# Top-16 attention: sums over sixteen values, weights normalised before the transposition, and the product copied out by ScalarE

## The diff under test

- The two groups of eight maxima are now written behind the 77 scores of each row, so that a row has 93 elements (TS). The largest, times -0.25, is made a bias by VectorE, and ScalarE takes the exponential of the 93 elements row by row, eight instructions for a unit, after the second group of maxima. GpSimd's subtraction is gone.
- VectorE sums the sixteen exponentials of each row and takes the reciprocal (top_sums, for unit n-1 in the middle of unit n).
- GpSimd multiplies the mask with the reciprocal, and the result with the exponentials.
- VectorE's normalisation after the product (both parts) is gone; ScalarE copies the product from PSUM (product_out), at step i for pair i // 2 - 2.
- The scores have three buffers where there were two, the mask four.

```diff
+        top_s = [ks_rest[:, i:i + 2, :].rearrange("p h (r s) -> p h r s", s=TS) for i in (0, 2, 14)]
+        top_w = [ks_rest[:, i:i + 2, 0:US // 2].rearrange("p h (r s) -> p h r s", s=S) for i in (4, 6, 8, 10)]
...
                 def top_exp(n):
-                    act.wait_ge(sem("topd"), at("topd", a, b, n // 2, n % 2))
-                    act.activation(top_p[n % 4], top_p[n % 4], ACT.Exp, scale=SCALE).then_inc(sem("tope"), mark("tope", a, b, n // 2, n % 2))
+                    act.wait_ge(sem("topv"), at("topv", a, b, n // 2, n % 2))
...
+                    for r in range(8):
+                        i = act.activation(top_p[n % 4][:, r, :], top_s[n % 3][:, r // 4, r % 4, :], ACT.Exp,
+                                           bias=top_bias[:, n % 4, r:r + 1], scale=SCALE)
+                    i.then_inc(sem("tope"), mark("tope", a, b, n // 2, n % 2))
+
+                def product_out(p):
+
+                    act.wait_ge(sem("pv"), at("pv", a, b, 2 * p + 1))
+                    gn = group_no[(a, b, p)]
+                    act.wait_ge(sem(f"pack{p % 2}"), at(f"pack{p % 2}", *group_key(gn - 2)))
+                    act.activation(onorm[:, (p % 2) * 512:(p % 2) * 512 + 512], sl[2 + 2 * (p % 2)][:, 0:512], ACT.Identity
+                                   ).then_inc(free(("o", a, b, p)), 1)
...
                     for r in range(8):
-                        i = dve.max(v8[:, n % 2, r, :], sc[rows[r]])
-                    i.then_inc(sem("topm"), mark("topm", a, b, p, u))
-                    dve.wait_ge(sem("topm"), at("topm", a, b, p, u))
...
+                        i = dve.max(sc[(*rows[r], slice(S, S + 8))], sc[(*rows[r], slice(0, S))])
+                    linked(i)
+                    dve.tensor_scalar(top_bias[:, n % 4, :].rearrange("p (h r) -> p h r", h=2), sc[:, :, :, S], -SCALE, None, ALU.mult)
...
                     for r in range(8):
-                        i = dve.match_replace(w[rows[r]], v8[:, n % 2, r, :], sc[rows[r]], TOPK_GONE)
+                        i = dve.match_replace(w[(*rows[r], slice(0, S))], sc[(*rows[r], slice(S, S + 8))], sc[(*rows[r], slice(0, S))], TOPK_GONE)
                     linked(i)
+                    if n:
+                        top_sums(n - 1)
...
+                def top_sums(n):
+
+                    dve.wait_ge(sem("tope"), at("tope", a, b, *divmod(n, 2)))
+                    linked(dve.tensor_reduce(top_sum[:, n % 4, :], top_p[n % 4][:, :, S:TS], AX.X, ALU.add))
+                    dve.reciprocal(top_inv[:, n % 4, :], top_sum[:, n % 4, :]).then_inc(sem("topr"), mark("topr", a, b, *divmod(n, 2)))
...
                     side(ahead[i])
+                    if kind == "top":
+                        continue
                     if per == 2 and i >= 4:
                         normalize(p - 2, i % 2)
...
-                        pool.tensor_tensor(top_p[n % 4].rearrange("p (h r s) -> p h r s", h=2, r=4),
-                                           top_s[n % 2].rearrange("p h (r s) -> p h r s", r=4),
-                                           v8[:, n % 2, :, 0:1].rearrange("p (h r) o -> p h r o", h=2).to_broadcast([P, 2, 4, S]), ALU.subtract).then_inc(sem("topd"), mark("topd", a, b, p, u))
...
+                    pool.wait_ge(sem("topw"), at("topw", a, b, *pu))
+                    pool.tensor_scalar(w, w, TOPK_GONE / 2, None, ALU.is_le).then_inc(sem("topk"), mark("topk", a, b, *pu))
+                    pool.wait_ge(sem("topk"), at("topk", a, b, *pu))
+                    pool.wait_ge(sem("topr"), at("topr", a, b, *pu))
+                    pool.tensor_tensor(w, w, inv, ALU.mult).then_inc(sem("topi"), mark("topi", a, b, *pu))
+                    pool.wait_ge(sem("topi"), at("topi", a, b, *pu))
+                    pool.tensor_tensor(p_, w, p_, ALU.mult).then_inc(sem("topp"), mark("topp", a, b, *pu))
```

More of the change, by code:

```diff
@@ L273, in build @@
         xnf = xn[:].rearrange("p a b -> p (a b)")
-        US = 8 * S
+        TS = S + 16
+        US, UT = 8 * S, 8 * TS
         vsf = vs[:].rearrange("p a b c -> p (a b c)")
[L276 to L282, removed]
+        top_p = [vsf[:, 1024 + i * UT:1024 + (i + 1) * UT].rearrange("p (r s) -> p r s", s=TS) for i in range(4)]
+        ks_rest = ks[:].rearrange("p a b -> p (a b)").bitcast(F32).rearrange("p (a n) -> p a n", a=H)[:, :, 128:128 + UT // 2]
+        top_s = [ks_rest[:, i:i + 2, :].rearrange("p h (r s) -> p h r s", s=TS) for i in (0, 2, 14)]
+        top_w = [ks_rest[:, i:i + 2, 0:US // 2].rearrange("p h (r s) -> p h r s", s=S) for i in (4, 6, 8, 10)]
+        top_sum = ks_rest[:, 12, 0:32].rearrange("p (a r) -> p a r", a=4)
+        top_inv = ks_rest[:, 12, 32:64].rearrange("p (a r) -> p a r", a=4)
+        top_bias = ks_rest[:, 13, 0:32].rearrange("p (a r) -> p a r", a=4)
         ksf = ks[:].rearrange("p a b -> p (a b)").bitcast(F32)
@@ L353, in free, with group_key, normalized @@
             return sem(f"free{where(key)[0]}")
+        def group_key(n):
+            return next(k for k, v in group_no.items() if v == n)
+        def normalized(eng, a, b, p):
+            if ATT[a]["kind"] == "top":
+                emptied(eng, ("o", a, b, p))
+            else:
+                eng.wait_ge(sem("on"), at("on", a, b, p))
         def tmp32_of(i, b, c):
@@ L694, in scores @@
                     if kind == "top":
-                        src = top_p[(2 * p + qh) % 4].rearrange("p (j q s) -> p j q s", j=2, q=4)
+                        src = top_p[(2 * p + qh) % 4]
                         for j in range(2):
@@ L698, in scores @@
                                 lo = j * 512 + t4 * P
-                                mm = pe.transpose(sl[k][0:S, lo:lo + P], src[:, j, t4, :], identf[:, :])
+                                mm = pe.transpose(sl[k][0:S, lo:lo + P], src[:, 4 * j + t4, 0:S], identf[:, :])
                     elif kind == "win":
@@ L1013, in top_side @@
                         n = 2 * p + u
[L1014 to L1019, removed]
+                        if n >= 3 or b:
+                            act.wait_ge(sem("topw"), at("topw", a, *((b, *divmod(n - 3, 2)) if n >= 3 else (b - 1, *divmod((15, 13, 14)[n], 2)))))
+                        src = filled(act, ("p1", a, b, p, u)).rearrange("p (j n) -> p j n", j=2)[:, :, 0:4 * S]
+                        act.activation(top_s[n % 3][:, :, :, 0:S], src.rearrange("p j (r s) -> p j r s", s=S), ACT.Identity
                                        ).then_inc(free(("p1", a, b, p, u)), 1)
@@ L1024, in top_exp @@
                 def top_exp(n):
-                    act.wait_ge(sem("topd"), at("topd", a, b, n // 2, n % 2))
-                    act.activation(top_p[n % 4], top_p[n % 4], ACT.Exp, scale=SCALE).then_inc(sem("tope"), mark("tope", a, b, n // 2, n % 2))
+                    act.wait_ge(sem("topv"), at("topv", a, b, n // 2, n % 2))
+                    if n == 0 and b == 0:
+                        act.wait_ge(sem("pv"), at("pv", *call_before(a, b), len(steps_of("win")) - 1))
+                    for r in range(8):
[8 more added lines that the diff above has]
+                                   ).then_inc(free(("o", a, b, p)), 1)
                 if kind == "top":
@@ L1043, in attn @@
                             top_exp(2 * HP - 1)
+                        if i >= 4 and i % 2 == 0:
+                            product_out(i // 2 - 2)
                     else:
                         act.activation(pr[0:nk, n % RP, :], src[0:nk, :], ACT.Exp, scale=SCALE).then_inc(free(("s", a, b, i)), 1)
+                if kind == "top":
+                    for p in (HP - 2, HP - 1):
+                        product_out(p)
             def mlp(m, b, lowering):
@@ L1055, in mlp @@
                         dve_done = calls_before_mlp(m)
-                        act.wait_ge(sem("on"), at("on", *dve_done, HP - 1))
+                        normalized(act, *dve_done, HP - 1)
                     for j in range(4 if m == "m1" else 8):
@@ L1349, in keep_top @@
                     n = 2 * p + u
-                    sc, w = top_s[n % 2], top_w[n % 2]
+                    sc, w = top_s[n % 3], top_w[n % 4]
                     emptied(dve, ("p1", a, b, p, u))
[L1352 to L1355, removed]
+                    rows = [(slice(None), r // 4, r % 4) for r in range(8)]
@@ L1356, in keep_top @@
                     for r in range(8):
-                        i = dve.max(v8[:, n % 2, r, :], sc[rows[r]])
-                    i.then_inc(sem("topm"), mark("topm", a, b, p, u))
-                    dve.wait_ge(sem("topm"), at("topm", a, b, p, u))
-                    if n >= 2:
-                        dve.wait_ge(sem("topp"), at("topp", a, b, (n - 2) // 2, n % 2))
+                        i = dve.max(sc[(*rows[r], slice(S, S + 8))], sc[(*rows[r], slice(0, S))])
+                    linked(i)
@@ L1362, in keep_top @@
+                    dve.tensor_scalar(top_bias[:, n % 4, :].rearrange("p (h r) -> p h r", h=2), sc[:, :, :, S], -SCALE, None, ALU.mult)
+                    if n >= 4:
```

(35 more changed lines are left out.)

## The computation

```python
def _topk_cross_attn(h, ctx, w_q, b_q, w_kv, b_kv, w_co, b_co):
    ...
    scores = jnp.einsum('bqhd,bkhd->bhqk', q, k) / jnp.sqrt(jnp.float32(D)).astype(h.dtype)
    top_s, top_i = jax.lax.top_k(scores, TOPK)      # TOPK = 16 of Lc = 77
    attn = jax.nn.softmax(top_s, axis=-1)
    v_bh = jnp.transpose(v, (0, 2, 1, 3))
    vg = jnp.take_along_axis(v_bh[:, :, None, :, :], top_i[..., None], axis=3)
    o = jnp.einsum('bhqk,bhqkd->bqhd', attn, vg).reshape(B, L, C)
    return o @ w_co + b_co
```

## The kernel as it stood

| | us |
|---|---|
| median of 3 executions | 1848.65 |
| lowest, highest | 1846.01, 1852.78 |
| the profiled execution's own time | 1848.23 |
| span of that execution | 1846.4 |
| busy in the span: TensorE, VectorE, ScalarE, GpSimd | 1340.2, 1250.7, 679.2, 526.3 |

### Profiler output for the unedited kernel

The page is one execution under the profiler, slowest core; times in us unless marked ns, Lnnn a source line. Parts: engine busy times, 40 slices in busy tenths (PEclk is TensorE's granted clock), DMA queues, the critical chain, the costliest instruction groups (busy, mean ns, idle before and its releaser), DMA issues. The chain is left out here.

```text
span 1846.4 us, 25586 instructions
## 1 busy us (share of the span) xinstructions
PE 1340.2 (73%) x9181; PEld 705.9 (38%) x9181; DVE 1250.7 (68%) x3124; ACT 679.2 (37%) x820; POOL 526.3 (29%) x388
## 2 busy tenths in 40 slices
PE   2586857778677786779875664545547998999996
PEld 2432611112211123325554443323324556655565
DVE  8567399883888857665547567996996874434443
ACT  0243126666066672245413241322332211334431
POOL 6344035001030013332307453763762700000000
PEclk9765869999689996759986866557558999899998
DMA  5422601000500003411043613003003200000000
GB/s 175 118 61 52 140 9 58 7 5 24 99 4 7 7 7 84 95 24 30 1 101 80 141 22 72 1 13 68 1 10 123 69 0 13 1 1 12 12 12 12
DMA packets 57855, 81.73 MB, mean 44 GB/s; under 512 B 18557, under 2 KB 29058, under 8 KB 57474
## 3 DMA queue, kind: packets, MB, share of 16 engines
q1 hardware_dynamic: 43906, 55.09, 12.1%
q10 hardware_dynamic: 10272, 13.47, 4.3%
q0 software_dynamic: 3552, 11.54, 2.1%
HBM read 52.05 MB, written 17.25 MB: 38 GB/s over the span
## 5 line engine op out<-in xcount | busy, mean ns | idle before, releaser
L1045 ACT ACTIVATE area<-psum 128x1024 f32<-128x1024 f32 (+1 forms) x352 | 346.2, 1028 | 367.5 <-PE psum L711 308.4
L1328 DVE TENSOR_REDUCE mhalves<-psum 128x2 f16<-128x1024 f32 x256 | 306.8, 1224 | 36.9 <-PE psum L657 31.1
L738 PE MATMUL psum<-area,vs 128*32 128x512 f32 (+1 forms) x1408 | 231.6, 738 | 10.1 <-ACT area L1045 5.5
L711 PE MATMUL psum<-qs,ks 49*128 49x512 f16 (+1 forms) x640 | 138.7, 445 | 67.3 <-DVE mhalves L1328 25.0
L1664 POOL TENSOR_SCALAR vare<-mv 128x8 f32<-128x8 f32 x16 | 3.9, 246 | 579.7 <-DVE mv L1281 579.7
L657 PE MATMUL psum<-ks,qs 49*128 49x512 f16 x512 | 108.1, 422 | 73.5 <-ACT area L1045 49.0
L518 PE MATMUL psum<-ht,wm 128*128 128x512 f16 x576 | 129.6, 386 | 14.3 <-ACT area L1069 8.4
L699 PE MATMUL psum<-identf,vs 128*77 128x128 f32 x256 | 63.7, 429 | 97.6 <-POOL vs L1728 97.6
L711 PEld LDWEIGHTS psum<-qs,ks 49*128 49x128 f16 (+1 forms) x640 | 31.9, 104 | 260.5 <-issue 113.0
L1700 POOL MEMSET qs<- 1x4096 uint32 x10 | 35.0, 3502 | 327.9 <-PE psum L711 310.5
L1330 DVE TENSOR_REDUCE m<-psum 128x8 f16<-128x616 f32 (+1 forms) x96 | 88.3, 936 | 49.8 <-PE psum L665 48.8
(11 more groups left out here) (209 smaller groups left out, 2443.6 us busy)
## 6 DMA issues: line engine op xcount, KB each, us to landing
scratch<-area SPq DMA_DIRECT2D x28, 512.0 KB, 5.7
ht<-onorm SPq DMA_DIRECT2D x288, 32.0 KB, 2.0
qs<-scratch SPq DMA_DIRECT2D x60, 128.0 KB, 4.3
qs<-scratch ACTq DMA_DIRECT2D x60, 128.0 KB, 4.3
ks<-scratch SPq DMA_DIRECT2D x24, 128.0 KB, 4.1
ks<-scratch ACTq DMA_DIRECT2D x24, 128.0 KB, 7.3
stage<-in_L_xcond_w_m_dram POOLq DMA_DIRECT2D x12, 256.0 KB, 3.1
stage<-in_L_xcond_e_w_dram POOLq DMA_DIRECT2D x12, 256.0 KB, 3.1
```

The source lines that it names most:

```text
L711: mm = pe.matmul(sl[k][0:nk, j * 512:(j + 1) * 512], ks[lo:lo + HALF, 2 * p + j, at_:at_ + nk], qs[lo:lo + HALF, p, qh * 512:(qh + 1) * 51 ...
L738: mm = pe.matmul(o[32 * c:32 * c + 32, :], vs[0:nk, vt, 2 * p + j, :], e[qh][0:nk, j, :], start=(kt == 0), stop=(kind != "self" or kt == T ...
L1045: act.activation(pr[0:nk, n % RP, :], src[0:nk, :], ACT.Exp, scale=SCALE).then_inc(free(("s", a, b, i)), 1)
L1328: dve.tensor_reduce(mhalves[:, p % 2, n, :, t:t + 1], src, AX.X, ALU.max, negate=True).then_inc(free(("p1", a, b, p, u)), 1)
```

## Expected

VectorE, busy 19.48 of 20 us, was taken to bound the layer. Its stretch grows 1.3 us in each of two batches, the tail stays even: +2.6 us, less a little for earlier packing, giving 1850 us, range 1841 to 1858.

## Timing with the edit

The edit hardly moved the run time (+0.37%).

| | kernel before | changed kernel |
|---|---|---|
| median, us (11 executions each) | 1851.31 | 1859.08 |
| lowest to highest, us | 1846.01 to 1858.79 | 1851.72 to 1864.07 |
| ratio, 95% interval | | 1.0037, 1.002 to 1.0053 |
| span of the profiled execution, us | 1846.4 | 1849.9 |
| busy: TensorE, VectorE, ScalarE, GpSimd, us | 1340.2, 1250.7, 679.2, 526.3 | 1339.3, 1238.3, 734.0, 527.9 |

The change makes the kernel slower by 0.2 to 0.53%, some 7 us. VectorE is busy 12 us less and the end is later all the same. The two spans differ by 3.5 us only: executions of one kernel scatter over 12 us, and the profiled ones are single ones. Outside of the changed layer the profiled execution of the changed kernel was 4.8 us shorter than that of the kernel before, inside it 8.2 us longer. So the layer is measured inside each trace, from VectorE's first maxima of a batch on.

What follows compares the result with a forecast made beforehand.

Steps and rivals of the forecast that it cites:

- the three small VectorE instructions added to each unit: In every unit on VectorE: bias, sum of 128 elements and reciprocal cost 0.58 us together, 9.3 us a batch.
- The slower case: Small dependent VectorE instructions cost 0.3 us or more, plus ScalarE waits: 1.1 us a unit, 1868 us; over 0.5% slower: 0.09.
- a growth of 1.3 us: The VectorE stretch of a batch's units grows by some 1.3 us: 9.3 us added, 8.0 us removed.
- The prediction's way to a faster end: The three added VectorE instructions cost only 0.3 us together, giving 1843 us; chance of over 0.5% faster: 0.12.
- VectorE bounds the layer: In the layer VectorE is busy 19.48 of 20 us, GpSimd only 12.80.
- Removing about 35 us of its work: Normalisation leaves VectorE, about 35 us over 16 head pairs, but most of it never delayed a unit.
- 8.0 us a batch between the units: Before unit 15 ends, VectorE has done only four normalisation parts 0 and three parts 1: 8.0 us a batch.
- ScalarE's exponentials: Eight rows of 93 take ScalarE 2.8 us; with copies about 5 us of a 6.6 us unit: no new stall.
- GpSimd's unit: GpSimd's work for each unit stays near 4.5 us.
- The tail: Behind the last unit: GpSimd multiplication up to 1.48 us added, 2.1 us VectorE work lost, 0.65 us ScalarE copy added: even.

## Review

### Why the prediction was wrong, and where it was right

The forecast was 1850 us, no change, in a range of 1841 to 1858. The kernel measured 1859.08 us, at a ratio of 1.0037 (1.002 to 1.0053).

**The main cause of the outcome.** The changed kernel has VectorE multiply the 8 maxima of each unit by a constant. This instruction usually takes 0.17 us, but the first one of each batch took 4.38 us: it starts 0.14 us after a GpSimd addition of 2048 elements (in each partition) that lasts 4.49 us, and ends with it. VectorE bounds the stage, so both 4.2 us are on the path. The layer grew by 8.2 us in the traces; the hold is 8.4 us, and all the rest sums to about zero. With the addition moved behind the sixteen units, and nothing else touched, every one of these multiplications took 0.17 us and the kernel 1849.76 us (ratio 0.9985, 0.9971 to 0.9999). With two such multiplications, whose output nothing reads, put into the kernel before, they took 4.38 us each and the kernel 1859.71 us (ratio 1.0042, 1.0025 to 1.0059).

**The step that failed** is the price of the three small VectorE instructions added to each unit (bias, sum, reciprocal): "I put the three at 0.58 us together", the same for every unit. The reading behind it was a reciprocal of 16 elements, 0.25 us. In a usual unit the three cost less than that, 0.47 us, but one of them could be held by another engine. The sum had no term for it; measured, it is 4.2 us a batch, 8.4 us in all. The slower case that the prediction warned of did not have it either: it blamed instruction overhead and ScalarE's late exponentials. Without the hold, the 16 units of a batch took 102.6 us where they had taken 103.2: 7.1 us of small instructions came in and 7.8 of normalisation went out, so that a gain of 0.6 us stood where a growth of 1.3 us was forecast. With the hold of 4.2 us they took 106.8. (The prediction's way to a faster end adds up to 1842.2 us by its own terms, 1848.65 - 2 x 3.2, and not to 1843.)

**It could have been read from the trace of the kernel before.** There an instruction of the same kind on VectorE, on 4 elements and far ahead of this layer, showed this by its line and in the timeline:

```profile
L1226 DVE TENSOR_SCALAR modc<-modc x7: 169/171/4478, 41.3 to 224.4; 128x4 f32<-128x4 f32 x7
```

```profile
41.27 4.50 POOL L1689 TENSOR_TENSOR x<-x,obias 128x2048 f32<-128x2048 f32 x1 [2.84 <-issue]
41.32 4.48 DVE L1226 TENSOR_SCALAR modc<-modc 128x4 f32<-128x4 f32 x1
```

And at the start of the layer the GpSimd addition stood right where the new instruction went, over the first unit's maxima and replacements, which it did not hold:

```profile
1281.52 1.21 DVE L1357 MAX8 ks<-ks 128x8 f32<-128x77 f32 x8
1281.83 0.72 POOL L1685 TENSOR_TENSOR gbias<-obias,gates 128x256 f32<-128x256 f32 x1 [3.00 <-issue]
1282.63 4.50 POOL L1689 TENSOR_TENSOR x<-x,gbias 128x2048 f32<-128x2048 f32 x1
1284.55 1.22 DVE L1368 MAX8 ks<-ks 128x8 f32<-128x77 f32 x8
```

The Trainium skill has the rule on its page "SBUF — State Buffer", section "Who interferes with whom": VectorE and GpSimd share a pair of SBUF ports, a tensor_scalar can enter the mode that takes it, and whichever of the two issues first holds it for its whole instruction. The multiplication of 4.38 us beside the addition of 4.49 us agrees. By the same section of the Trainium skill, a VectorE instruction with at most one SBUF input and outside these modes does not contend with GpSimd. The reciprocal's 0.20 us inside the same addition would agree, if a reciprocal stays outside these modes, which the section does not say. No run here looks at the ports themselves.

**What was right.** VectorE bounds the layer before and after (19.48 and 19.55 of 20 us). Removing about 35 us of its work bought almost nothing, because the greater part stood behind the last unit: the prediction counted 8.0 us a batch between the units, and 7.8 were measured. ScalarE's exponentials were no stall in the units: eight took 2.21 us, estimated at 2.8. GpSimd's unit is 1.75 + 1.22 + 1.49 = 4.46 us, where about 4.5 was forecast.

**The tail was half right.** The prediction called it even in both batches: one more GpSimd multiplication behind the last unit, against VectorE's normalisation replaced by a shorter ScalarE copy. In batch 0 it grew by 1.3 us. There the path runs through GpSimd's extra multiplication (1.22 us) to TensorE's product, behind which the next transpositions stand in TensorE's order. VectorE's normalisation was never on that path, so that removing it gave nothing back; without GpSimd's multiplication this stretch went from 10.3 to 9.0 us, the length it had before. In batch 1 TensorE waits for the packed product. Where TensorE's product of the last pair took 3.6 us, this wait ended 16.3 us after the last unit in the kernel before, 16.1 us with the addition moved and 14.8 us without the multiplication. So the multiplication costs 1.3 us there too, but with the ScalarE copy in place of the normalisation 1.5 us come back, and the forecast of an even tail holds. The whole tail of batch 1 came out at -0.2 us, with 0.2 us lost to TensorE's product at a slightly lower granted clock (0.54 against 0.57). Over both batches that is +1.1 us, a small miss.

The addition of all terms: 8.4 (hold) - 1.3 (the units less the old normalisation, both batches, as measured) + 1.3 - 0.2 = 8.2 us.

### What to carry to other kernels

Before a small VectorE instruction is put into a stretch where GpSimd works, look in the trace for the same kind of instruction elsewhere and compare its longest time with its median: 171 ns against 4478 ns says that its cost is set by what GpSimd does at that moment. Then either keep GpSimd's long additions out of the stretch (moving one behind it took the ratio to the kernel before from 1.0037 to 0.9985) or use another kind of instruction and look at its own longest time: a reciprocal was not held, but a VectorE TENSOR_TENSOR was. And work taken off the busiest engine counts only where it stood between the units that this engine is busy with; here 7.8 of about 17.5 us a batch did.

### What the runs showed of the hardware that was not expected

- A VectorE TENSOR_SCALAR on 8 elements lasted as long as the GpSimd TENSOR_TENSOR that was under way: 4.38 us in 4.49, six times in three kernels. Under the same addition MAX8, MATCH_REPLACE8 and RECIPROCAL ran at their usual 0.22, 0.22 and 0.20 us.
- It is not TENSOR_SCALAR alone. In the trace of the kernel before, elsewhere, a VectorE TENSOR_TENSOR with two inputs from SBUF took 4.88 us under the same kind of addition, against a median of 0.69 us:

```profile
L1461 DVE TENSOR_TENSOR area<-onorm,area x64: 679/693/4876, 847.4 to 1531.2; 128x512 f16<-128x512 f32 x64
```

- Not every GpSimd instruction does this. The mask's TENSOR_SCALAR on GpSimd ran from 1314.53 to 1316.28 us, and VectorE's multiplication took its 0.17 us inside it (1315.53), as in the other units. The section of the Trainium skill named above ("SBUF — State Buffer", "Who interferes with whom") lets whichever of the two issues first hold the pair for its whole instruction, which would make VectorE wait 0.75 us there; the trace shows no wait. Whether the kind of GpSimd's instruction, its size, or the roughness of GpSimd's spans makes the difference was not tried.
